# Batch 0 of x turned on TensorE, relays shared by two queues, another order of the first loads

## The edit

The rows of batch 0 are loaded once, as whole rows into kept, copied by VectorE into 128 x 128 pieces (`first_x`, a view of `blocks[0]`) and transposed by TensorE with a unit matrix that GpSimd makes; before, they were loaded twice, as blocks and as rows. The quadrants now hold the column blocks 0, 2, 1, 3, so that each half of a relay lies in one quadrant of SP and one of ScalarE, and each queue issues four of the eight copies. SP's program up to the end of stage 0 is written out in a new order, and ScalarE's loads of that time are moved too.

```diff
@@ -9,15 +9,18 @@
 P = 128
 QUADRANTS = 4
 BLOCK = P // QUADRANTS
+COLUMNS_OF = (0, 2, 1, 3)
 BANK = 512
 RING = 4
 LEAD = 3
-WARM_UP = 20
+WARM_UP = (14, 22)
 FIRST = 2
 ROWS_AT = 4
 
 
...
 
 
 
@@ -70,6 +73,7 @@
         turned = sb("turned", [P, RING, 2, BANK], F32)
         w_hi = sb("w_hi", [P, RING, 2, BANK], F32R)
         w_lo = sb("w_lo", [P, RING, 2, BANK], F32R)
+        unit_matrix = sb("unit_matrix", [P, P], F32)
         primer = sb("primer", [P, 2], F32)
         held = sb("held", [1, 2, B], mybir.dt.int32)
         warm = sb("warm", [P, BANK], mybir.dt.bfloat16)
@@ -82,7 +86,10 @@
         first_hi_ready = sem("first_hi_ready")
         first_lo_ready = [sem(f"first_lo_ready{t}") for t in range(2)]
         raw_landed = [[sem(f"raw_landed{s}{h}") for h in range(HALVES)] for s in range(2)]
-        x0_blocks_landed = sem("x0_blocks_landed")
+        first_x_landed = [sem(f"first_x_landed{i}") for i in range(ROWS)]
+        first_x_spread = sem("first_x_spread")
+        ones_ready = sem("ones_ready")
+        unit_matrix_ready = sem("unit_matrix_ready")
         x_blocks_landed = [sem(f"x_blocks_landed{s}") for s in range(2)]
         x_landed = [sem(f"x_landed{s}") for s in range(KEPT)]
         primer_ready = sem("primer_ready")
@@ -107,39 +114,52 @@
             layer, b = layer_of(stage), batch_of(stage)
             return queue.value_load(held[0:1, layer, b:b + 1], min_val=0, max_val=(A0, A1)[layer] - 1)
 
+        first_x = blocks[0].rearrange("p c j -> p (c j)").rearrange("p (i t m) -> p i t m", i=ROWS, t=TILES)
+        def load_first_x(queue, i):
+            queue.dma_start(kept[0][:, i, :], x[0, P * i:P * (i + 1), :]).then_inc(first_x_landed[i], 16)
+        def columns(q):
+            return slice(WIDE * COLUMNS_OF[q], WIDE * (COLUMNS_OF[q] + 1))
         def load_half(queue, quadrants, stage, adapter, h):
             weights = (weights0, weights1)[layer_of(stage)]
             for q in quadrants:
                 queue.dma_start(
                     raw[stage % 2][h][BLOCK * q:BLOCK * (q + 1), :, :],
-                    weights[adapter, BANK * h:BANK * (h + 1), WIDE * q:WIDE * (q + 1)]
+                    weights[adapter, BANK * h:BANK * (h + 1), columns(q)]
                     .rearrange("(b k) j -> k b j", k=BLOCK),
                 ).then_inc(raw_landed[stage % 2][h], 16)
 
         def load_x_blocks(queue, quadrants, b, landed):
             for q in quadrants:
                 queue.dma_start(blocks[stage_of(0, b) % BLOCKS][BLOCK * q:BLOCK * (q + 1), :, :],
-                                x[b, :, WIDE * q:WIDE * (q + 1)].rearrange("(c r) j -> r c j", r=BLOCK)
+                                x[b, :, columns(q)].rearrange("(c r) j -> r c j", r=BLOCK)
                                 ).then_inc(landed, 16)
 
         def load_x_kept(queue, b):
             queue.dma_start(kept[b % KEPT][:, :, :], x[b].rearrange("(i p) j -> p i j", p=P)
                             ).then_inc(x_landed[b % KEPT], 16)
 
+        def load_second_x(queue, i):
+            queue.dma_start(kept[1][:, i, :], x[1, P * i:P * (i + 1), :]).then_inc(x_landed[1], 16)
+        def relay(queue, quadrants, b, h):
+            stage = stage_of(0, b)
+            queue.wait_ge(added, ADDS * stage + ROWS * (h + 1))
+            for q in quadrants:
+                if COLUMNS_OF[q] // 2 == h:
+                    for g in range(QUADRANTS):
+                        queue.dma_start(blocks[stage_of(1, b) % BLOCKS][BLOCK * q:BLOCK * (q + 1),
+                                                                        g:S // BLOCK:QUADRANTS, :],
+                                        kept[b % KEPT][BLOCK * g:BLOCK * (g + 1), :, columns(q)]
+                                        ).then_inc(relaid[b % 2], 16)
         EVEN, ODD = (0, 1), (2, 3)
         block = ctx.enter_context(nc.Block())
 
         @block.sync
         def _(sp):
-            def relay(b, h):
-                stage = stage_of(0, b)
-                sp.wait_ge(added, ADDS * stage + ROWS * (h + 1))
-                for q in range(QUADRANTS // HALVES * h, QUADRANTS // HALVES * (h + 1)):
-                    for g in range(QUADRANTS):
-                        sp.dma_start(blocks[stage_of(1, b) % BLOCKS][BLOCK * q:BLOCK * (q + 1), g:S // BLOCK:QUADRANTS, :],
-                                     kept[b % KEPT][BLOCK * g:BLOCK * (g + 1), :, WIDE * q:WIDE * (q + 1)]
-                                     ).then_inc(relaid[b % 2], 16)
             def store(b, h, tiles=slice(0, ROWS)):
                 stage = stage_of(1, b)
                 sp.wait_ge(added, ADDS * stage + ROWS * h + tiles.stop)
@@ -148,20 +168,31 @@
                              kept[b % KEPT][:, tiles, cols]).then_inc(stored[b % KEPT], 16)
 
             sp.dma_start(held[0:1, 0, :], ids0).then_inc(ids_landed[0], 16)
-            load_x_blocks(sp, EVEN, 0, x0_blocks_landed)
+            load_first_x(sp, 0)
             sp.wait_ge(ids_landed[0], 16)
             adapter = adapter_of(sp, 0)
-            for h in range(HALVES):
-                load_half(sp, EVEN, 0, adapter, h)
-            load_x_kept(sp, 0)
+            load_half(sp, EVEN, 0, adapter, 0)
+            load_half(sp, EVEN[:1], 0, adapter, 1)
+            load_half(sp, EVEN[1:], 0, adapter, 1)
             load_x_blocks(sp, EVEN, 1, x_blocks_landed[1])
             adapter = adapter_of(sp, 1)
-            for h in range(HALVES):
-                load_half(sp, EVEN, 1, adapter, h)
-            load_x_kept(sp, 1)
+            load_half(sp, EVEN[:1], 1, adapter, 0)
+            load_half(sp, EVEN[1:], 1, adapter, 0)
+            load_half(sp, EVEN[:1], 1, adapter, 1)
+            load_half(sp, EVEN[1:], 1, adapter, 1)
+            load_second_x(sp, 0)
+            sp.wait_ge(ids_landed[1], 16)
+            adapter = adapter_of(sp, 2)
+            relay(sp, EVEN, 0, 0)
+            sp.wait_ge(first_turned, 2 * FIRST)
+            sp.wait_ge(w_turned, PAIRS - FIRST)
+            load_half(sp, EVEN[:1], 2, adapter, 0)
+            load_half(sp, EVEN[1:], 2, adapter, 0)
+            relay(sp, EVEN, 0, 1)
+            sp.wait_ge(w_turned, UNITS - FIRST)
+            load_half(sp, EVEN, 2, adapter, 1)
             load_x_kept(sp, 2)
-            sp.wait_ge(ids_landed[1], 16)
-            for stage in range(STAGES):
+            for stage in range(1, STAGES):
                 after = stage + 2
                 layer, b = layer_of(stage), batch_of(stage)
                 for h in range(HALVES):
@@ -176,10 +207,10 @@
                         sp.wait_ge(rows_turned, PAIRS * (after - 2))
                         load_x_blocks(sp, EVEN, b + 1, x_blocks_landed[(b + 1) % 2])
                     if layer == 0:
-                        if h == 0 and b > 0:
+                        if h == 0:
 
                             sp.wait_ge(rows_turned, PAIRS * (stage_of(1, b) - 2))
-                        relay(b, h)
+                        relay(sp, EVEN, b, h)
                     elif stage < LAST or h == 0:
                         store(b, h)
             for i in range(ROWS):
@@ -216,6 +247,12 @@
                 nc.vector.tensor_tensor(w_lo[:, u, 0, :], turned[:, u, 0, :], w_hi[:, u, 0, :].bitcast(F32),
                                         ALU.subtract).then_inc(first_lo_ready[0], 1)
 
+            def spread_first_x(i):
+                spread = first_x[:, i, :, :].rearrange("p t (a b r) -> p a t b r", a=2, b=2)
+                rows = kept[0][:, i, :].rearrange("p (b a t r) -> p a t b r", a=2, b=2, r=BLOCK)
+                for half in range(2):
+                    nc.vector.tensor_copy(spread[:, half], rows[:, half]).then_inc(first_x_spread, 1)
             def turn_rows(stage, g):
                 nc.vector.transpose(
                     a_turned[g][:, :, :].rearrange("p t (c k) -> p t c k", k=BLOCK),
@@ -235,8 +272,8 @@
             def add_half(stage, h):
                 b = batch_of(stage)
                 dve.wait_ge(multiplied, UNITS * stage + PAIRS * (h + 1))
-                if h == 0 and layer_of(stage) == 0:
-                    dve.wait_ge(x_landed[b % KEPT], 16 * (b // KEPT + 1))
+                if h == 0 and layer_of(stage) == 0 and b > 0:
+                    dve.wait_ge(x_landed[b % KEPT], 16 * (b // KEPT + (0, 2, 1, 1)[b % KEPT]))
                 for i in range(ROWS):
                     add_rows(stage, h, i)
 
@@ -247,9 +284,9 @@
                 else:
                     dve.wait_ge(relaid[batch_of(stage) % 2], RELAID * (batch_of(stage) // 2 + 1))
 
-            dve.wait_ge(x0_blocks_landed, LOADED)
-            for g in range(PAIRS):
-                turn_rows(0, g)
+            for i in range(ROWS):
+                dve.wait_ge(first_x_landed[i], 16)
+                spread_first_x(i)
             for g in range(PAIRS):
                 row_remainders(0, g)
             dve.wait_ge(raw_landed[0][0], LOADED)
@@ -269,7 +306,7 @@
                     if u == 0 and stage > 0:
                         add_half(stage - 1, 1)
```

(65 more changed lines are left out.)

## The program it belongs to

```python
def _L0_cond_ref(x, weight, adapter_ids):      # 16 matrices
    w = weight[adapter_ids]
    return jnp.einsum('bij,bkj->bik', x, w)

def _L1_cond_ref(x, weight, adapter_ids):      # 8 matrices
    w = weight[adapter_ids]
    return jnp.einsum('bsi,boi->bso', x, w)

x = x + _L0_cond_ref(x, L0_cond_weight, itok_B_1_14)
x = x + _L1_cond_ref(x, L1_cond_weight, itok_B_3_7)
```

## The kernel as it stood

| what | value |
|---|---|
| median of three runs | 387.74 us |
| the profiled execution, its own time | 388.59 us |
| its span in the profile | 386.8 us |
| mean granted TensorE clock | 0.982 |
| TensorE busy | 357.8 us, 92% of the span |
| GpSimd busy | 304.9 us, 79% |
| VectorE busy | 264.6 us, 68% |
| ScalarE busy | 169.7 us, 44% |
| first product of stage 0 starts | 17.01 us |
| TensorE from 60 to 80 us | 6.43 us busy, granted clock 0.68 |
| TensorE from 100 to 120 us | 20.00 us busy, 90 products, granted clock 1.00 |
| moved by DMA | 100.82 MB, mean 261 GB/s |

### One profiled run, no edit

The page is one execution under the profiler, slowest core; times in us unless marked ns, Lnnn a source line. Parts: engine busy times, 40 slices in busy tenths (PEclk is TensorE's granted clock), DMA queues, the critical chain, the costliest instruction groups (busy, mean ns, idle before and its releaser), DMA issues.

```text
span 386.8 us, 5006 instructions
## 1 busy us (share of the span) xinstructions
PE 357.8 (92%) x1556; PEld 291.4 (75%) x1556; DVE 264.6 (68%) x324; ACT 169.7 (44%) x196; POOL 304.9 (79%) x134
## 2 busy tenths in 40 slices
PE   0889995099999999999999999999999999999996
PEld 0477873088888888888888888888888888888885
DVE  1765920697959595977959595977959595977921
ACT  2353620345454463635454463635454463635430
POOL 0179772399889888888889888888889898888880
PEclk9999999589999999999999999999999999999999
DMA  8999999999999999999999999999999999991111
GB/s 199 327 333 342 312 339 269 214 255 222 295 327 317 215 254 304 345 278 221 292 351 319 221 266 334 334 279 225 296 347 312 222 285 312 227 203 66 57 54 54
DMA packets 93090, 100.82 MB, mean 261 GB/s; under 512 B 5012, under 2 KB 86932, under 8 KB 93076
## 3 DMA queue, kind: packets, MB, share of 16 engines
q1 hardware_dynamic: 53570, 57.69, 57.9%
q10 hardware_dynamic: 39506, 43.00, 42.1%
HBM read 83.89 MB, written 8.39 MB: 239 GB/s over the span
## 4 chain that ended last, share of the span: by engine, by line
PE 80%; DMA 8%; POOL 5%; issue 2%; DVE 1%; SPq 1%; ACT 1%; ACTq 0%; POOLq 0%
PE acc L386 80%; POOL w_lo L363 5%; DMA raw<-weights 3%; DMA blocks<-kept 3%; DMA blocks<-x 2%; SPq L139 1%; DVE turned L202 1%; ACT w_hi L291 1%; DVE kept L233 1%; ACT a_hi L299 0%; DVE a_turned L220 0%; ACTq L301 0%; ACTq L113 0%; ACTq L121 0%; POOLq L372 0%
## 5 line engine op out<-in xcount | busy, mean ns | idle before, releaser
L363 POOL TENSOR_TENSOR w_lo<-turned,w_hi 128x1024 fp32r<-128x1024 f32 x126 | 301.5, 2407 | 54.6 <-ACT w_hi L291 54.6
L386 PE MATMUL acc<-w_hi,a_hi 128*128 128x512 f32 x512 | 200.6, 392 | 16.4 <-POOL w_lo L363 14.6
L291 ACT CAST w_hi<-turned 128x1024 fp32r<-128x1024 f32 x126 | 132.9, 1055 | 165.3 <-PE acc L386 112.9
L386 PE MATMUL acc<-w_lo,a_hi 128*128 128x512 f32 x512 | 200.0, 391 | 0.0
L386 PE MATMUL acc<-w_hi,a_lo 128*128 128x512 f32 x512 | 199.9, 390 | 0.0
L202 DVE STREAM_TRANSPOSE turned<-raw 128x1024 f32<-128x1024 f32 x126 | 149.1, 1212 | 7.9 <-DMA raw<-weights 7.6
L386 PEld LDWEIGHTS acc<-w_hi,a_hi 128*128 128x128 f32 x512 | 96.6, 189 | 39.1 <-POOL w_lo L363 15.4
L386 PEld LDWEIGHTS acc<-w_hi,a_lo 128*128 128x128 f32 x512 | 96.5, 189 | 20.1
L386 PEld LDWEIGHTS acc<-w_lo,a_hi 128*128 128x128 f32 x512 | 96.5, 189 | 20.0
L233 DVE TENSOR_TENSOR kept<-acc,kept 128x512 f32<-128x512 f32 x64 | 41.2, 684 | 83.6 <-PE acc L386 83.6
L220 DVE STREAM_TRANSPOSE a_turned<-blocks 128x512 f32<-128x512 f32 x64 | 44.0, 692 | 25.9 <-DMA blocks<-kept 18.0
(11 more groups left out here) (5 smaller groups left out, 0.6 us busy)
## 6 DMA issues: line engine op xcount, KB each, us to landing
raw<-weights SPq DMA_DIRECT2D x64, 512.0 KB, 14.3
raw<-weights ACTq DMA_DIRECT2D x64, 512.0 KB, 12.0
blocks<-kept SPq DMA_DIRECT2D x128, 64.0 KB, 8.4
out<-kept SPq DMA_DIRECT2D x15, 512.0 KB, 14.2
kept<-x ACTq DMA_DIRECT2D x5, 1024.0 KB, 16.8
blocks<-x SPq DMA_DIRECT2D x16, 256.0 KB, 13.0
blocks<-x ACTq DMA_DIRECT2D x16, 256.0 KB, 11.1
kept<-x SPq DMA_DIRECT2D x3, 1024.0 KB, 18.7
```

The source lines that it names most:

```text
L291: nc.scalar.copy(w_hi[:, u % RING, :, :], turned[:, u % RING, :, :]).then_inc(w_hi_ready, 1)
L363: nc.gpsimd.tensor_tensor(w_lo[:, slot, :, :], turned[:, slot, :, :], w_hi[:, slot, :, :].bitcast(F32), ALU.subtract).then_inc(w_lo_ready, 1)
L386: done = pe.matmul(acc[h][i][:, :], rows, weights[:, u % RING, t, :], start=tile == 0 and rows is hi and weights is w_hi, stop=tile == TIL ...
```

## Forecast, written ahead of the run

After its start the kernel was taken as paced by TensorE, except for the gap in stage 1; 387.7 - 13.0 (gap) - 2.0 (clock) + 1.0 (start) + 1.0 (rest of gap) = 374.7 us, 8 times in 10 between 371.0 and 381.5.

## On the chip

The kernel now needs 2.8% less time.

| | before | after |
|---|---|---|
| median | 387.73 us (4 runs) | 376.39 us (4 runs, 375.74 to 378.21) |
| ratio, 95% interval | | 0.9716 [0.9671, 0.976] |
| span of the profiled execution | 386.8 us | 374.0 us |
| its own time | 388.59 us | 375.77 us |
| mean granted TensorE clock | 0.982 | 0.995 |

What follows compares the result with a forecast made beforehand.

Steps and rivals of the forecast that it cites:

- TensorE's gap in stage 1: TensorE out of weights while VectorE waits for batch 0's relays: said to shrink from 13 us to 0 to 2.
- The landing: Last copy of batch 0's rows from kept into blocks: estimated to land at 54 to 60 us, before at 71.25.
- two queues sharing the issues of batch 0: Batch 0's relays: eight issues of 0.6 us each shared by two queues, then some 9 us to land.
- The rest of the gap: What stays of TensorE's gap in stage 1 after the change: 0 to 2 us, entered in the sum as +1.0 us.
- The clock after the gap: 138 TensorE products after the gap ran at a lowered clock, 0.242 us each: about 2 us of that goes.
- The start: Turn on TensorE and 22 warm-up products end near 18 us, where the first product ran at 17.0: +1.0 us.
- The strongest way to a slower kernel: ScalarE held by a full queue between roundings, weights late in most of seven later batches, 3 us each: about 396 us.
- The step that counted every us of the gap as won: The sum's term for TensorE's gap in stage 1: the whole 13.0 us subtracted from the kernel's time.

## Looking back

### Why the prediction was right

The prediction said 374.7 us, between 371.0 and 381.5; measured were 376.39 us against 387.73, 2.8% less. The main cause is the one it named: TensorE's gap in stage 1. The rows of batch 0 that layer 1 needs are copied from one buffer to another by DMA; the last copy landed at 71.26 us before and at 58.33 us after, and TensorE's waits for weights fell from 14.6 us to 3.1. But the gain was there in every run only with the later copies shared by two queues as well, which the prediction did not see.

**The landing.** It expected 54 to 60 us, and 58.33 is inside, partly by luck. It had ScalarE's copies go out at about 47 us, in 2.4 us, and land some 9 us later; they went out from 43.81 us on, in 3.14 us, and the last took 11.99 us to land, so that two errors of 3 us cancel. A kernel that is the same up to the second batch's copies had its last copy land at 61.56 us, outside the range.

It also counted on two queues sharing the issues of batch 0, and that part was wrong. With batch 0's copies issued by SP alone VectorE started on them at 59.02 us and the kernel took 374.21 us, 0.961 of the kernel before where the change has 0.972. SP's new order is what brings most of the landing forward: put alone into the kernel before, it let VectorE start on the copies at 61.15 us instead of 71.28. Sharing alone left that at 70.66. Loading batch 0 of x once and turning it on TensorE is worth 3 to 4 us: with batch 0 loaded and turned as before the changed kernel took 380.78.

**The rest of the gap.** Given as 0 to 2 us, taken as 1.0; measured 3.1 in two waits. This term was sized too small by 2 us. As 1.6 us of shorter waits, which the prediction left out, went with the gap of 13.0, the saving came to 11.5 us where 12.0 was counted. The prediction let only the landing decide what stays. The second of the two waits, 1.55 us before 71.23, comes from ScalarE instead: the weights that it had to round were turned by VectorE at 64.83 us, but ScalarE stood in its own issues until 67.58 (start, us, what; in brackets the idle time before):

```profile
63.72 3.86 ACTq L153 DMA_DIRECT2D blocks<-kept  x4
67.67 1.05 ACT L328 CAST w_hi<-turned 128x1024 fp32r<-128x1024 f32 x1 [3.54 <-DVE turned L233]
```

**The clock after the gap.** About 2 us were to come back (2.8 by its own figures: 138 products at 0.242 us each, less the same at the 20 us for ninety that it compares with). TensorE of the kernel before, in stretches of 2 us behind its gap of 13.0 us (us, busy, products, clock, DMA share, GB/s):

```profile
76.00:78.00 2.00, 1.26 (x3) 0.50 1.15 205
78.00:80.00 2.00, 2.00 (x6) 0.50 1.12 210
80.00:82.00 2.00, 2.00 (x9) 0.83 1.09 297
```

At 0.50, which is 1.2 of 2.4 GHz, half of 1.26 and of 2.00 us is lost, and at 0.83 a sixth of 2.00: 2.0 us. After the change the clock stays at 1.00 from 60 to 100 us. The term was right.

**The start.** It added 1.0 us because it had 22 warm-up products end at 18 us. They ended at 13.7, and the first product came at 17.20 where it had been 17.01. The start does cost more, but through the clock: it fell to 0.50 after TensorE had stood 3.50 us, and had stayed at 1.00 after 1.68. TensorE after the change, in stretches of 2 us (us, busy, products, clock, DMA share, GB/s):

```profile
14.00:16.00 2.00, 0.00 (x0) 1.00 1.10 348
16.00:18.00 2.00, 0.81 (x2) 0.65 1.10 347
18.00:20.00 2.00, 2.00 (x6) 0.50 1.10 346
20.00:22.00 2.00, 2.00 (x10) 1.00 1.11 347
```

Six products took from 17.20 to 19.89, 0.45 us each where 0.227 is usual: 1.3 us. The length of the idle time does not decide this by itself: with the same start and all relays on SP, quadrants dealt, TensorE stood 3.61 us before its first product and the clock stayed at 1.00 from 14 to 22 us.

Added up: 14.6 less 3.1 is 11.5, with 2.0 of clock back, less 1.3 and 0.2 at the start, 12.0 us of the 12.8 by which the profiled span is shorter; 0.8 is not accounted for.

**The strongest way to a slower kernel.** It was named as ScalarE, held by a full queue in its own issues (issues that take several us in place of 0.6), at 3 us in most of seven batches. It is real. With the relays alone changed ScalarE stood 6.16 us over four copies and TensorE then waited 6.58 us. In the changed kernel it costs 1.55 us in stage 1, shown above, and does not return after 80 us. ScalarE's relay issues from 80 to 330 us (ns, min, median, max):

```profile
L153 ACTq DMA_DIRECT2D blocks<-kept x44: 609/618/732, 105.3 to 324.9; - x44
```

With the relays shared but the quadrants in natural order it did return: in the run of 406.09 us ScalarE stood 3.44 to 6.89 us over its four copies in twelve of the fourteen relays of the seven later batches, VectorE waited 18.6 us for ScalarE's roundings and TensorE 24.2 us for weights. So the prediction had named a way that the kernel can take, though not with the change's own layout in any run measured.

**What it missed.** The step that counted every us of the gap as won left out that loads go on while TensorE stands. The gap had been giving SP's queue a lead. With SP's order alone changed, the gap shrank to 3.78 us, and the kernel took 395 to 400 us in three runs of four; in the profiled one ten waits for weights, 41.9 us, came after 90 us. With all relays back on SP and quadrants in natural order the changed kernel took 393.06. With the relays of batches 1 to 7 on SP and quadrants dealt, two kernels took 374.4 to 378.2 us in four runs and 392 to 397 in five. When VectorE was then held once in stage 1, in the kernel with all relays on SP and quadrants dealt, so that TensorE stood 16.5 us, every later wait for weights was gone in the profiled run, and the time was 391 to 393 in five of six runs, no longer than most without the hold. So a gap closed without relief for SP's queue is paid back in most runs, and sharing the later relays is that relief: with them shared and the quadrants dealt all 17 runs of four kernels were between 372.8 and 386.8 us. SP's waits for sums and free buffers from 80 to 330 us, a measure of its room, were 62.0 us before, 37.4 with the new order alone and 165.6 after the change. Sharing in natural order of the quadrants was not enough in every run (378.5 twice, then 383.1, 390.0 and 406.1).

The Trainium skill, page "DMA: Bandwidth & Descriptors", section "Issuing engines are not separate DMA queues", says that a second issuing engine saves only the time of issue, usually small against the transfer. Here that time was not small: before the change SP once took 12.26 us to issue eight copies that take 0.6 us each on a queue with room and land in 8.4 us (median). That page also has all issuing engines on the same 16 DMA engines, and the traces are in line with it: the packets of the two queues took 57.9% and 42.1% of the 16 engines' span before, and 51.3% and 47.7% after, together 100.0% and 99.0%.

**Left open.** Why a kernel that has fallen behind moves less, 270 GB/s from 140 to 300 us against 293 with the lead, at the same busy share of the DMA engines, was not isolated; nor was why one program takes now one course and now the other, as no program was profiled on both. Why a relay into one half of the partitions is worse is open too: that kernel also divided the copies between the queues by their source rows and not by quadrants. ScalarE's own new order of loads and VectorE's earlier addition in stage 0 were not tried alone.

### What to carry to other kernels

A gap of the compute engine can be what lets a queue run ahead. Before counting it as won, ask whether the issuing engine with the most bytes keeps up without it: here one queue had 57.7 of 100.8 MB, and closing most of the gap without moving any of that cost more than it gave in three runs of four. And an order of issues is judged by when each issue gets out, not by when it is ready: short copies that are waited for go ahead of megabytes that are not.

### What the runs showed of the hardware that was not expected

- In the kernel before the issue of a DMA of 64 KB took 0.585 us at the shortest and 7.80 us at the longest, that of a weight load of 512 KB 0.316 and 9.94 us; a queue is called full here by the long ones. An engine that computes and issues stands still for that long.
- One program, on one chip, can take 374.4 us and 396.7 us in runs that follow each other. A single run of such a kernel decides nothing. The profiled runs of 392 us and more that were not held had five to twelve waits for weights after 60 us, those under 387 at most two.
- After an idle stretch of 3.50 us ahead of the first product TensorE ran six products at 1.2 GHz; after one of 1.68 us, and in another run after one of 3.61 us, the clock stayed at 2.4 GHz. After the gap of 13.00 us it was at 1.2 GHz. The page "TensorE: Matmul & The Clock Gate" of the Trainium skill, section "What's actually happening", has these two levels, lowered when TensorE has been idle; the traces show both levels, and that a few us without a product lower the clock in one run and not in another.
